# Two output products held back to the end of each attention stage of a two-layer decoder

## What was changed

In the last group of a stage the events `WO6-` and `WO7-` (the last two output products of the last but one group) are dropped from the list. They stand in the list behind it instead, as `WO6--` in front of the value transpose and `WO7--` behind the first probability transpose. The first output product of the last group moves behind the third probability transpose. To have a list of its own, the last group is taken out of each engine's loop. The held products keep the one bank that they had.

```diff
@@ -74,8 +74,10 @@
         ev = events("U_0 VT1- U_1 PT0- WS0- WS1- U_2 PV0- PT1- WS2- WS3- U_3 WO0- PV1- U_4 PT2- WO1- U_5 PV2- WO2- SC0 "
                     "PT3- WO3- SC1 U_6 PV3- WO4- U_7 WO5- U_8 WO6- U_9 WO7- SC2 U_10 SC3 U_11 VT0")
     if not project:
-        return events(("" if rms else "VT1- ") + "PT0- WS0- WS1- PV0- PT1- WS2- WS3- PV1- WO0- PT2- WO1- PV2- WO2- PT3- WO3- "
-                      "PV3- WO4- WO5- WO6- WO7-")
+        return events("WO6-- " + ("" if rms else "VT1- ") + "PT0- WO7-- WS0- WS1- PV0- PT1- WS2- WS3- PV1- PT2- WO0- WO1- "
+                      "PV2- WO2- PT3- WO3- PV3- WO4- WO5- WO6- WO7-")
+    if project == "last":
+        return [e for e in ev if e[0] != "WO" or e[1] < 6]
     return [e for e in ev if attend or not e[2]]
 
 
@@ -584,7 +586,7 @@
 
             def project_out(i, t, tail):
                 st.need(pe, "o_ready", 8 * i + 2 * (t // 2) + 2)
-                st.need(pe, "x_added", 8 * i + t - 1 if tail else 8 * i + t)
+                st.need(pe, "x_added", 8 * i + t - 1 if tail and t else 8 * i + t)
                 if tail and t == 1:
                     st.need(pe, *(("ss_out", 32) if st.rms else ("v_ready", 16)))
                 bank = wo_bank(t, tail)
@@ -614,7 +616,7 @@
                     elif kind == "PV":
                         probs_v(j, n)
                     elif kind == "WO":
-                        project_out(j, n, tail)
+                        project_out(j, n, tail and age == 1)
 
             if st.name != "attn0":
                 pe.wait_ge(const_set, 2)
@@ -623,10 +625,13 @@
                 pe.wait_ge(fs["c"], 4)
             run(0, schedule(st.rms, True, False))
             run(1, schedule(st.rms, True, True))
-            with pe.Fori(2, NKV) as i:
+            with pe.Fori(2, NKV - 1) as i:
                 run(i, schedule(st.rms, True, True))
+            run(NKV - 1, schedule(st.rms, "last", True))
             for kind, t, age in schedule(st.rms, False, True):
                 run(NKV, [(kind, t, age)], True)
+                if age == 2:
+                    continue
                 if st.name == "attn0" and (kind, t) == ("WO", 4):
                     pe_xattn_setup(pe)
                 if kind == "WO" and t >= 2 and st.name != "attn0":
@@ -706,10 +711,13 @@
                 act.wait_ge(*stage_end(st.before))
             run(0, later(schedule(st.rms, True, False), ("SC",), 2))
             run(1, later(schedule(st.rms, True, True), ("SC",), 2))
-            with act.Fori(2, NKV) as i:
+            with act.Fori(2, NKV - 1) as i:
                 run(i, later(schedule(st.rms, True, True), ("SC",), 2))
+            run(NKV - 1, later(schedule(st.rms, "last", True), ("SC",), 2))
             for kind, t, age in schedule(st.rms, False, True):
                 run(NKV, [(kind, t, age)])
+                if age == 2:
+                    continue
                 if st.name == "attn0" and (kind, t) in (("WO", 3), ("WO", 5)):
                     act_xattn_setup(act, int(t == 5))
                 if kind == "WO" and t >= 2 and st.name != "attn0":
@@ -819,7 +827,7 @@
                                                     f32(oth[:, n % 2, :, half]), ALU.subtract).then_inc(A["o_ready"], 1)
                     elif kind == "WO":
                         st.need(dve, "wo_done", 8 * j + n + 1)
-                        bank = wo_bank(n, isinstance(i, int) and i == NKV)
+                        bank = wo_bank(n, isinstance(i, int) and i == NKV and age == 1)
                         nc.vector.tensor_tensor(xtile(n), bank[:, :], xtile(n), ALU.add).then_inc(A["x_added"], 1)
                     elif kind == "WS":
                         st.need(dve, "wo_hi", 4 * j + n + 1)
@@ -847,10 +855,13 @@
             if not st.before:
                 dve.wait_ge(x_in, 16)
             run(1, order(True, True))
-            with dve.Fori(2, NKV) as i:
+            with dve.Fori(2, NKV - 1) as i:
                 run(i, order(True, True))
+            run(NKV - 1, order("last", True))
             for kind, t, age in order(False, True):
                 run(NKV, [(kind, t, age)])
+                if age == 2:
+                    continue
                 if st.name == "attn0" and (kind, t) in (("WO", 2), ("WO", 5)):
                     dve_xattn_setup(dve, int(t == 5))
                 if kind == "WO":
```

## The computation

```python
q, k, v = x @ wq.T, src @ wk.T, src @ wv.T    # 32 query heads, 8 key/value heads, of 128
# xattn1 only: q, k = rmsnorm(q), rmsnorm(k)
s = einsum("bhqd,bhkd->bhqk", q, k) * scale + mask      # 64 x 64 per head and sequence
o = einsum("bhqk,bhkd->bhqd", softmax(s), v)
x = layernorm(x + o @ wo.T)
```

## Where the time went without the edit

| | us |
|---|---|
| median of 3 runs | 2505.59 |
| lowest, highest | 2502.17, 2510.26 |
| profiled execution | 2508.61 |
| its span | 2506.8 |
| TensorE busy | 2412.6 (96%) |
| VectorE busy | 1198.5 (48%) |
| ScalarE busy | 787.2 (31%) |
| GpSimd busy | 738.8 (29%) |

### Its profile

The page is one execution under the profiler, slowest core; times in us unless marked ns, Lnnn a source line. Parts: engine busy times, 40 slices in busy tenths (PEclk is TensorE's granted clock), DMA queues, the critical chain, the costliest instruction groups (busy, mean ns, idle before and its releaser), DMA issues.

```text
span 2506.8 us, 35240 instructions
## 1 busy us (share of the span) xinstructions
PE 2412.6 (96%) x12594; PEld 1927.3 (77%) x12594; DVE 1198.5 (48%) x2215; ACT 787.2 (31%) x1512; POOL 738.8 (29%) x686
## 2 busy tenths in 40 slices
PE   8999999999999989998999999999899999999987
PEld 6888888876555557776788888887788888888876
DVE  2444443447777753435343444445345444543565
ACT  2222222223666652221322222222133233322220
POOL 4122212203222226444322122211444333333232
PEclk9999999998999999999999999999789999999989
DMA  4111111100000033220201111110111011101000
GB/s 136 43 39 38 38 38 42 33 18 11 15 11 15 10 113 125 78 73 25 70 27 35 38 42 40 38 31 1 56 43 39 18 33 38 42 21 33 17 30 34
DMA packets 51409, 101.84 MB, mean 41 GB/s; under 512 B 8592, under 2 KB 11152, under 8 KB 50832
## 3 DMA queue, kind: packets, MB, share of 16 engines
q1 hardware_dynamic: 51344, 100.97, 12.7%
HBM read 98.85 MB, written 2.10 MB: 40 GB/s over the span
## 4 chain that ended last, share of the span: by engine, by line
PE 81%; DVE 7%; issue 6%; POOL 3%; ACT 2%; DMA 0%; DVEq 0%; POOLq 0%; ACTq 0%; SPq 0%
PE pb L257 21%; PE pb L259 19%; PE pb L258 19%; PE pb L528 7%; PE pb L581 4%; PE pb L540 2%; PE pb L1092 2%; PE pb L1106 2%; PE pb L568 2%; POOL f_wl L1540 1%; PE pb L1073 1%; POOL f_il L1548 1%; PE pb L1080 1%; DVE x_kmx L1250 1%; DVE x_qmx L1259 1%
## 5 line engine op out<-in xcount | busy, mean ns | idle before, releaser
L257 PE MATMUL pb<-xTh,wh 128*128 128x512 f32 x1024 | 424.6, 415 | 10.0 <-DVE xTl L1800 8.6
L259 PE MATMUL pb<-xTh,wl 128*128 128x512 f32 x1024 | 409.2, 400 | 0.0
L258 PE MATMUL pb<-xTl,wh 128*128 128x512 f32 x1024 | 408.8, 399 | 0.0
L823 DVE TENSOR_TENSOR X<-pb,X 128x512 f32<-128x512 f32 x192 | 132.8, 692 | 415.7 <-PE pb L259 415.6
L257 PE MATMUL pb<-woh,oth 128*128 128x512 f32 x768 | 322.6, 420 | 0.3
L258 PE MATMUL pb<-wol,oth 128*128 128x512 f32 x768 | 307.9, 401 | 0.0
L259 PE MATMUL pb<-woh,otl 128*128 128x512 f32 x768 | 307.6, 400 | 0.0
L893 POOL TENSOR_TENSOR sc_sb<-sc_sb,rs 128x512 f32<-128x512 f32 x96 | 100.0, 1045 | 678.1 <-DVE rs L790 678.1
L657 ACT ACTIVATE q_sb<-pb 128x512 f32<-128x512 f32 x192 | 114.6, 597 | 434.3 <-PE pb L259 434.3
L257 PEld LDWEIGHTS pb<-xTh,wh 128*128 128x128 f32 x1024 | 196.2, 192 | 52.8 <-issue 10.4
L259 PEld LDWEIGHTS pb<-xTh,wl 128*128 128x128 f32 x1024 | 195.0, 190 | 48.1
(11 more groups left out here) (209 smaller groups left out, 4218.3 us busy)
## 6 DMA issues: line engine op xcount, KB each, us to landing
raw<-in_a_in SPq DMA_DIRECT2D x144, 256.0 KB, 2.7
raw<-in_a_out SPq DMA_DIRECT2D x96, 256.0 KB, 2.6
f_q<-in_f_q SPq DMA_DIRECT2D x21, 512.0 KB, 3.9
f_s<-in_f_s SPq DMA_DIRECT2D x21, 512.0 KB, 5.4
X<-in_x SPq DMA_DIRECT2D x1, 2048.0 KB, 10.9
x_craw<-in_ctx SPq DMA_DIRECT2D x8, 256.0 KB, 2.6
x_ct<-in_ctxT_pair SPq DMA_DIRECT2D x16, 128.0 KB, 2.1
f_c<-in_ctxT SPq DMA_DIRECT2D x2, 1024.0 KB, 5.1
```

The costliest lines, as they stand in the source:

```text
L257: nc.tensor.matmul(out, w_hi, x_hi, start=start, stop=False)
L258: nc.tensor.matmul(out, w_hi, x_lo, start=False, stop=False)
L259: return nc.tensor.matmul(out, w_lo, x_hi, start=False, stop=stop)
L823: nc.vector.tensor_tensor(xtile(n), bank[:, :], xtile(n), ALU.add).then_inc(A["x_added"], 1)
```

## On the chip

New time over old: 0.9956, so close to no change.

The changed kernel takes 2495.52 us (median of 7, 2487.16 to 2501.60) where the kernel before takes 2506.14 us (median of 7, 2502.17 to 2511.42). The ratio is 0.9956, with a 95% interval of 0.9937 to 0.9975: 0.44% faster, about 10.6 us, outside both sets' noise. The profiled execution, 2501.60 us with a span of 2499.8 us, is the slowest of the seven, so its trace shows 7.0 us of gain and not 10.6.

A forecast was written before the change was run, and what follows sets the result against it. The prediction took TensorE (96% busy) to bound the kernel, except at the ends of the three attention stages. Gains of about 3.5, 3.5 and 2 us, 9 us in all, gave 2496.5 us, range 2490 to 2503.5.

The forecast's parts named there:

- the clock is a part of the gain: Stage ends: first probability-value product and second transposes at full clock, about 1.3 us; first output product up to 1.6 us.
- the wait before the second probability-value product grows: Non-RMS stage ends: output-weight splits run first on VectorE and ScalarE, so this wait grows from 1.57 to about 3 us.
- The new wait for the last query copy: Last group: without the product in between, the scores of pair 2 wait about 0.9 us for this copy.
- the forecast 1.7: Each non-RMS stage: idle time falls by 4.0 - 0.9 - 1.4 = 1.7 us.
- xattn1 gains 2 us: End of xattn1: about 2 us of gain, with idle time falling by nearly nothing.
- the new waits in the last group: xattn1: square sums wait about 0.9 us, last scores about 1.1 us more, second held product about 2 us.
- its term for the clock: xattn1: idle time falls by nearly nothing and the clock gives the rest of the stage's 2 us.
- 9 us is the sum of three stage ends: Whole kernel: about 3.5 us, 3.5 us and 2 us from attn0, attn1 and xattn1, 9 us in all.

## Review

### Why the total was right, and where its terms were not

**The cause.** The kernel is faster because two output products now run in waits that TensorE had at the ends of attn0 and attn1. That saves 3.95 and 3.98 us there, 7.9 of the 10.6 us, in two parts of different kinds: 2.36 us a stage of idle time, and 1.6 us a stage because TensorE stays at full clock longer. With the last group only taken out of the loops and the old order kept, both ends had their old length (53.43 and 53.58 us, against 53.44 and 53.47 before and 49.49 after), so the order does it, not the loops. With the first output product put back in its old place the kernel took 2493.94 us, the same as the full change, so no gain of that move shows. Taking the last group out of the loops adds a small gain of its own, 2.3 and 2.6 us in two measurements.

**That the clock is a part of the gain: right, and it is larger than it looks.** Before, TensorE idled 5.55 us at such a stage end and its granted clock over the stretch was 0.90 of full. With useless matmuls in the waits of the kernel before, the clock was 1.00 and each end was 2.9 us shorter, though nothing useful was moved; the kernel took 2499.49 us against 2505.68 us. The Trainium skill, "TensorE: Matmul & The Clock Gate", section "What's actually happening", has it that the slow state, 1.2 GHz, is the default and that activity releases it to 2.4 GHz. The trace agrees: the 128x512 matmuls there were 0.63 us long behind the waits and 0.39 to 0.40 us with the waits filled; their starts were 0.43 and 0.23 us apart.

**That the wait before the second probability-value product grows: right in kind, 2.36 us where about 3 us was forecast.** The splits of the output weights and an addition now stand in front of what that product waits for. This wait is, most of the time, why the change gets only 1.6 of the 2.9 us that the clock is worth: nine useless matmuls in it brought the clock of the stretch from 0.97 to 1.00 and each end from 49.49 to 47.88 us. But with the wait unfilled and the first output product in its old place, the end of attn0 kept full clock too (47.99 us), and the end of attn1 did not (49.59 us), so the wait alone doesn't decide it. The new wait for the last query copy is 0.7 us, with 0.9 forecast. So idle time fell by 2.36 us and not by the forecast 1.7, and a non-RMS stage gained 4.0 us and not 3.5.

**That xattn1 gains 2 us: wrong.** Its end became 2.44 us longer (48.61 to 51.05 us). The forecast had the new waits in the last group, and they came smaller than it said (0.69, 0.87 and 0.98 us, where it had about 0.9, 1.1 and 2); idle time fell from 48.61 - 42.24 = 6.37 to 51.05 - 45.28 = 5.77 us. What failed is its term for the clock, a gain of about 2 us there. The clock fell from 0.86 to 0.83: both score steps ran at half clock, 3.65 us each, where they took 2.33 and 1.89 us before, which is 3.1 us and accounts for the 3.04 us by which busy time grew. The output products that stood beside them are gone and short waits are new; which of the two brings the clock down no run separates. How much this costs varies with the clock: two other kernels that hold back in xattn1 took 49.53 us (clock 0.86) and 48.11 us (0.89) there, against 48.57 to 48.66 us in the four traces with the old lists. With xattn1 left as it was and only attn0 and attn1 changed, the kernel took 2495.69 us, the same as with all three changed. So the medians show no gain from xattn1, though they couldn't show one of 2 us either, and in the changed kernel's own trace it lost.

**That 9 us is the sum of three stage ends: right in size, by other terms.** In the one trace the three stage ends give 3.95 + 3.98 - 2.44 = 5.5 us, of the 7.0 us that it is shorter, and the medians are 10.6 us apart. Two terms were not in the sum. First, taking the last group out of the loops: alone it gave 2503.37 us (ratio 0.9986, interval 0.9976 to 0.9996) and, repeated, 2502.58 us (0.9991, interval 0.9980 to 1.0002). Both traces show 3.0 us less in the first 150 us behind the end of attn1, at a clock of 0.88 and not 0.86; the changed kernel has this too (146.16 us against 149.04). With the two ends of 7.9 us this makes 10.2 to 10.5 us, and the kernel with xattn1 left as it was is 10.0 us faster than the one before: these two ends and the loops carry the gain as far as the medians resolve it. Second, the clock granted in stretches that the change doesn't touch. In the changed kernel's trace the start of the first cross-attention is 1.3 us shorter (68.91 against 70.21 us, clock 0.85 and not 0.83), and the work behind the end of xattn1 also 1.3 us shorter (71.91 against 73.21 us, clock 1.00 and not 0.98). The seam between the first cross-attention and the feed-forward part is 5.65 us longer, at a clock of 0.94 where it was 0.99:

```profile
884.76:1013.04 128.28, 115.08 (x481) 0.99 0.32 115
```

```profile
878.38:1012.31 133.93, 121.07 (x481) 0.94 0.32 110
```

The first line is of the kernel before, the second of the changed one, both of TensorE (stretch, length, busy time and count, clock, DMA share, GB/s). This is the larger part of why the profiled execution, 2501.60 us, is slower than the changed kernel's median of 2495.52 us. The kernel with xattn1 left as it was bears this out: its profiled execution, too, is 6 us over its median, and from the start of that seam to the scores that open the end of attn1 it takes as long (806.30 us, against 806.34 in the changed kernel and 800.68 before). The forecast came from the touched code alone. It had 7 us for attn0 and attn1, which gave 7.9, and 2 us for xattn1, which neither the trace nor the medians show; that the sum came out near all the same is luck, since 2.3 to 2.6 us from taking the last group out of the loops, which it did not have, stood in for them.

**What stays open.** Why the clock between attn1 and xattn1 is better once the last group is out of the loops; what xattn1 loses in the median; why the clock sometimes holds over the wait of 2.36 us; and where the other 6 of the 9.2 us come from that filling this wait with useless matmuls gave (2495.52 to 2486.29 us). There is one trace for each kernel (two for the one that was repeated), and untouched stretches differ between them by up to 6.7 us through the clock.

### What to carry to other kernels

Where a matmul-bound kernel has short waits with small matmuls between them, count the clock as well as the idle time: here a stage end of 53.4 us had 5.6 us of idle time, and its clock cost 2.9 us more. Work held back for such a wait seems worth it only if the place that it leaves stays dense. In attn0 and attn1 it did; in xattn1, by its trace, small matmuls and short waits were left, and the half clock among them cost more (3.0 us) than the idle time that was saved (0.6 us). Look at what the other engines queue behind the moved work too, since here it made the next wait longer and the clock mostly fell there.

### What was not expected of the hardware

- Useless matmuls made the kernel faster: 64 of them, all in waits, brought 2505.68 to 2499.49 us. Nine of them in the one wait of 2.36 us that the change leaves in attn0 and attn1, on top of the change, gave 2486.29 us.
- The clock fell to half at short waits: at waits of 2.41, 1.57 and 1.57 us in a row before the change, and at one of 2.36 us after it, though not each time (at five of six such stage ends). Small transposes and half-height matmuls stood around them; whether they matter, no run shows.
- The clock differs between kernels far away from what was edited. The unchanged middle groups of xattn1 took 488.85 us with the change and 482.16 us with the filled wait on top of it, at clocks of 0.95 and 0.96, with idle times of 0.73 and 0.74 us.
